# A transformer kernel's layer changes: next layer's weights, position keys and biases prepared inside the last batch of a layer, loops written out, empty tail of the first batch left out

### What does this kernel compute?

```python
for i in range(L):                       # L = 4
    q, k, val = split(h @ W_qkv[i])      # each 4 x 512 x 16 x 64
    kr = (r @ W_r[i]).reshape(s_len, H, DH)
    AC = einsum('bqhd,bkhd->bhqk', q + u, k)
    BD = einsum('bqhd,khd->bhqk', q + v, kr)
    prob = softmax((AC + BD) * inv_sqrt_d)
    vec = einsum('bhqk,bkhd->bqhd', prob, val)
    h = layer_norm(h + vec @ W_o[i], ln1_g[i], ln1_b[i])
    ff = relu(h @ W_ff1[i] + b_ff1[i]) @ W_ff2[i] + b_ff2[i]
    h = layer_norm(ff, ln2_g[i], ln2_b[i])
```

### What does the change do?

In the last batch of layers 0, 1 and 2, window `w` now also does the preparation of pair `w` for the next layer: two DMAs bring its columns of `w_r` and `w_qkv` into a staging buffer, ScalarE and GpSimd split the latter, PE computes the position keys (`position`) and the bias (`biases`) into bank B, and ScalarE and VectorE copy them out. The last pair's bias is done in window 0 of the next layer's first batch. Scores run ahead over the layer's end too. The layer loop is written out on every engine, with counts as constants in place of registers. Batch 0 has no tail, and window 0 has no product of probabilities and values; the memsets of the zeroed buffers go. The weights of the tail are loaded a little later and in two parts.

```diff
+        kr_at = {(0, 5): 0, (1, 6): 1, (2, 6): 2, (3, 6): 3, (4, 6): 4, (5, 5): 5, (6, 5): 6, (7, 6): 7}
+        bias_at = {(1, 2): 0, (2, 4): 1, (3, 4): 2, (4, 4): 3, (5, 3): 4, (6, 3): 5, (7, 4): 6}
+        BIAS_LAST = (0, 3)
+        def rolls(it):
+            return it % B == B - 1 and it < N_IT - 1
 # sync engine
+                def next_weights(it, p):
+                    l, n = it // B + 1, rolled(it, p)
+                    c = slice(p * P, (p + 1) * P)
+                    if n:
+                        sp.wait_ge(s_kr, HP + n)
+                        sp.wait_ge(s_split, 3 + n)
+                    sp.dma_start(stage[:, 0, :], w_r[l][:, c]).then_inc(s_rin, 16)
+                    sp.dma_start(stage[:, 1:4, :], w_qkv[l].rearrange("d (i n) -> d i n", i=3)[:, :, c])\
+                      .then_inc(s_raw, 16)
 # scalar engine, steps of the last batch of a layer
+                        if rolls(it) and after(w, s) in bias_at:
+                            bias_out(l + 1, bias_at[after(w, s)], psB)
+                        if rolls(it) and s == 4:
+                            split_next(it, w)
+                        if rolls(it) and after(w, s) in kr_at:
+                            kr_out(it, kr_at[after(w, s)])
 # vector engine
-                dve.memset(prob_t[:, 1], 0.0).then_inc(s_ca, 1)
-                dve.memset(moved[:], 0.0).then_inc(s_init, 1)
 # tensor engine
-                with pe.Fori(0, L) as l:
-                    for p in range(HP + 1):
...
-                    for b in range(B):
-                        batch(l * B + b, b + 1 < B)
+                for it in range(N_IT):
+                    n, l, more = it, it // B, it + 1 < N_IT
+                    roll = rolls(it)
...
+                        if s % 2 == 0 and i + N_SC < N_IT * NT:
+                            scores(i + N_SC)
...
+                            if w and roll:
+                                pe.wait_ge(s_krr, rolled(it, w - 1) + 1)
+                            project_k(m + 1)
...
+                        if n and (w, s) in out_at:
+                            project_out(n, out_at[w, s])
+                        if s in PV_AT and m:
+                            prob_v(m - 1, PV_AT[s])
...
+                        if roll and (w, s) in bias_at and w > 1:
+                            p = bias_at[w, s]
+                            free_b(m)
+                            pe.wait_ge(s_krr, rolled(it, p) + 1)
...
+                            biases(p, psB)
...
+                        if roll and (w, s) in kr_at:
+                            free_b(m)
+                            if w > 1:
+                                bias_read(l + 1, w - 1)
+                            pe.wait_ge(s_rin, 16 + 16 * (rolled(it, w) + 1))
+                            position(w, stage[:, 0, :], psB)
```

More of the change, by code:

```diff
@@ L318, in sb @@
             return sb_in(own, name, shape, dt)
[L321 to L324, removed]
+        N_PROB = 4
+        AHEAD = 3
+        N_SC = 4
+        NB = NT // 2
+        N_IT = L * B
+        N_W = 9
+        w_hi = sb("w_hi", [P, 3, H * DH], F32R)
+        w_lo = sb("w_lo", [P, 3, H * DH], F32R)
         o_w = sb("o_w", [P, HP, D])
@@ L418, in transformer, with tail_weights, rolled, three_pass @@
         ga = prob[:, 1, :].rearrange("p (b d) -> p b d", b=B)
[L420 to L427, removed]
+        def tail_weights(n):
+            return ((n - 1) // B + 1) * 16 * N_W
+        def rolls(it):
+            return it % B == B - 1 and it < N_IT - 1
+        def rolled(it, p):
+            return it // B * HP + p
+        def three_pass(pe, ps, left_hi, left_lo, m_hi, m_lo):
+            pe.matmul(ps, left_hi, m_hi, start=True, stop=False)
+            pe.matmul(ps, left_hi, m_lo, start=False, stop=False)
+            return pe.matmul(ps, left_lo, m_hi, start=False, stop=True)
         def scale_rows(eng, count, g, b_row, done, dst=y[:]):
@@ L473, in early_loads @@
             load_f2(sp, 0)
-            load_rows(sp, 0)
+            load_rows(sp, 0, range(5))
         def early_pool(pool):
-            for t in (vu_pad[:], v_tok[:, 1], h_tok[:, B * T:, :]):
-                pool.memset(t, 0.0).then_inc(s_zero, 1)
-            pool.memset(rec_row[:], 0.0).then_inc(s_rrow, 1)
+            pool.memset(vu_pad[:], 0.0).then_inc(s_zero, 1)
         modulate_in(nc, sem, bank, ident, h_tok, h_feat, silu_c, sets_in, x, c, wmod,
@@ L536, in spread_rec @@
                                      .to_broadcast([DH, T, P])).then_inc(s_rrow, 16)
[L537 to L546, removed]
-                    for w in range(HP):
[L549 to L582, removed]
-                sp.wait_ge(s_xlo, L * B + 1)
-                sp.wait_ge(s_done, L * B + 1)
+                def tail_loads(it, w):
+                    l = it // B
+                    if it % B == 0 and w == 2:
+                        sp.wait_ge(s_o, it)
+                        load_o(sp, l)
+                    if it % B == 0 and w == 5:
+                        sp.wait_ge(s_f1c, it * FB)
+                        load_f1(sp, l)
+                    if it % B == 0 and w == 6:
+                        sp.wait_ge(s_f2, it)
+                        load_f2(sp, l)
+                    if it % B == 0 and w == 7:
+                        sp.wait_ge(s_hn, it)
+                        load_rows(sp, l, (0, 1))
+                    if it % B == 1 and w == 0:
+                        load_rows(sp, l, (2, 3, 4))
@@ L645, in _ @@
-                with pool.Fori(0, L) as l:
-                    for part in range(3):
-                        n = H * DH
-                        lo, hi = ((qk_lo[:, 0:n], qk_hi[:, 0:n]), (qk_lo[:, n:], qk_hi[:, n:]),
-                                  (vw_lo[:], vw_hi[:]))[part]
-                        pool.wait_ge(s_split_hi, l * 3 + part + 1)
-                        pool.tensor_tensor(lo, w_raw[part], hi.bitcast(F32), ALU.subtract)\
-                            .then_inc(s_split, 1)
-                    k_low(l * B, 0)
-                    for b in range(B):
-                        batch(l * B + b, b - 1 if b else pool.snap(prev, min_val=0, max_val=B), b + 1 < B)
-                    pool.reg_mov(prev, B - 1)
@@ new lines, in _ @@
+                for part in range(3):
+                    pool.wait_ge(s_split_hi, part + 1)
+                    pool.tensor_tensor(w_lo[:, part], w_raw[part], w_hi[:, part].bitcast(F32), ALU.subtract)\
+                        .then_inc(s_split, 1)
+                k_low(0)
+                for it in range(N_IT):
+                    n = it
+                    for w in range(HP):
+                        m = it * HP + w
+                        if m + 1 < N_IT * HP:
+                            k_low(m + 1)
+                        if n and w == 2:
+                            root(2 * n - 1)
+                            pool.wait_ge(s_w, tail_weights(n))
+                            scale_rows(pool, 2 * n - 1, 0, 1, s_z)
+                        if n and w == 5:
+                            root(2 * n)
+                            scale_rows(pool, 2 * n, 2, 3, s_hn)
+                            residual(n)
+                        if rolls(it):
+                            split_next(it, w)
@@ new lines, in kr_out @@
+                def kr_out(it, p):
+                    act.wait_ge(s_kr, HP + rolled(it, p) + 1)
+                    act.activation(kr_feat[:, p, :], psB[:], ACT.Copy).then_inc(s_krr, 1)
+                for p in range(HP + 1):
+                    if p < HP and p % 2 == 0:
+                        act.wait_ge(s_kr, p + 1 if p < HP - 2 else HP)
+                        act.activation(kr_feat[:, p, :], psS[p % 2][:], ACT.Copy).then_inc(s_krc[0], 1)
+                    if p >= 1:
+                        bias_out(0, p - 1, bias_bank[(p - 1) % 2])
+                    if p == 3:
+                        act.wait_ge(s_raw, 32)
+                    if 3 <= p < 6:
+                        act.activation(w_hi[:, p - 3], w_raw[p - 3], ACT.Copy).then_inc(s_split_hi, 1)
@@ L706, in batch @@
+                q_high(0)
+                for n in range(T):
+                    v_out(0, n, v_first[n])
+                for i in range(AHEAD):
+                    exponential(i)
+                for it in range(N_IT):
+                    n, l = it, it // B
                     for j in range(NT):
                         w, s = j // 8, j % 8
-                        if j + AHEAD < NT or more:
-                            exponential(it, j + AHEAD)
+                        i, m = it * NT + j, it * HP + w
+                        more = it + 1 < N_IT
+                        if i + AHEAD < N_IT * NT:
+                            exponential(i + AHEAD)
@@ new lines, in k_high @@
+                def k_high(m):
+                    dve.wait_ge(s_k, m + 1)
+                    if m:
+                        dve.wait_ge(s_klo, m)
+                    if m >= B * HP and m // HP % B == 0:
```

(154 more changed lines are left out.)

712 lines of the change are left out of this document (291 added, 421 removed).

### Where does the old version spend its time?

The page is one execution under the profiler, slowest core; times in us unless marked ns, Lnnn a source line. Parts: engine busy times, 40 slices in busy tenths (PEclk is TensorE's granted clock), DMA queues, the critical chain, the costliest instruction groups (busy, mean ns, idle before and its releaser), DMA issues. The chain is left out here.

```text
span 2357.1 us, 47863 instructions
## 1 busy us (share of the span) xinstructions
PE 2159.4 (92%) x14040; PEld 1411.7 (60%) x14040; DVE 1593.6 (68%) x4291; ACT 1427.3 (61%) x3188; POOL 357.9 (15%) x294
## 2 busy tenths in 40 slices
PE   5998999998989999989999999989989999958998
PEld 2665666653656666645565656536656666548997
DVE  6676768775676768666767787757768776753125
ACT  4665767665666666656656666656656666614542
POOL 4111111111111111112201120211111111111000
PEclk9999999998999999989999999989999999989999
DMA  3454545453454555462555555544545554550000
GB/s 84 144 172 153 170 151 173 152 177 112 154 173 154 173 151 174 147 185 84 173 163 158 165 162 162 162 136 140 167 151 171 157 178 143 170 143 1 0 0 19
DMA packets 397240, 330.19 MB, mean 140 GB/s; under 512 B 43560, under 2 KB 393136, under 8 KB 396464
## 3 DMA queue, kind: packets, MB, share of 16 engines
q1 hardware_dynamic: 396976, 327.06, 45.6%
HBM read 191.15 MB, written 135.79 MB: 139 GB/s over the span
## 5 line engine op out<-in xcount | busy, mean ns | idle before, releaser
L685 ACT ACTIVATE prob<-prob,neg_max 128x512 f32<-128x512 f32 x1024 | 735.7, 719 | 592.0 <-DVE neg_max L818 590.0
L818 DVE CUSTOM_DVE_ANT_0 prob<-bank,kr_bias 128x512 f32<-128x512 f32 x1024 | 679.5, 674 | 465.1 <-PE bank L1016 413.0
L1049 PE MATMUL bank<-moved,v_tok 128*64 128x256 f32 x2064 | 531.3, 403 | 21.7 <-DMA moved<-crossing 20.9
L1049 PE MATMUL bank<-prob_t,v_tok 128*64 128x256 f32 x2064 | 531.4, 403 | 0.0
L1049 PEld LDWEIGHTS bank<-moved,v_tok 128*64 128x64 f32 x2064 | 274.0, 143 | 217.4 <-issue 90.8
L619 POOL TENSOR_TENSOR k_lo<-k_sum,k_hi 128x512 fp32r<-128x512 f32 x128 | 164.0, 1281 | 1424.3 <-DVE k_hi L806 1424.3
L1026 PE MATMUL bank<-ident,prob 128*128 128x128 f32 x2048 | 320.4, 280 | 55.0 <-ACT prob_t L692 55.0
L827 DVE STREAM_TRANSPOSE blocks<-prob 128x512 f32<-128x512 f32 x512 | 356.6, 697 | 11.2 <-DMA crossing<-blocks 9.9
L1026 PEld LDWEIGHTS bank<-ident,prob 128*128 128x128 f32 x2048 | 242.1, 142 | 176.8 <-ACT prob_t L692 88.4
L692 ACT ACTIVATE prob_t<-bank 128x512 f32<-128x512 f32 x512 | 296.5, 579 | 51.0 <-PE bank L1026 51.0
L1016 PE MATMUL bank<-k_hi,q_hi 64*128 64x512 f32 x1024 | 256.0, 496 | 22.8 <-DVE q_lo L796 19.4
(11 more groups left out here) (174 smaller groups left out, 2809.0 us busy)
## 6 DMA issues: line engine op xcount, KB each, us to landing
crossing<-blocks SPq DMA_DIRECT2D x256, 512.0 KB, 3.6
moved<-crossing SPq DMA_DIRECT2D x1024, 128.0 KB, 2.7
rec_row<-rec_out SPq DMA_DIRECT2D x256, 128.0 KB, 3.0
rec_out<-rec_t SPq DMA_DIRECT2D x512, 1.0 KB
v_tok<-in_L_attn_W_qkv SPq DMA_DIRECT2D x4, 1024.0 KB, 7.7
o_w<-in_L_attn_W_o SPq DMA_DIRECT2D x5, 512.0 KB, 4.9
f_w<-in_L_attn_W_ff SPq DMA_DIRECT2D x10, 256.0 KB, 3.5
kr_feat<-in_L_attn_W_r SPq DMA_DIRECT2D x4, 512.0 KB, 4.9
```

Source lines behind the costliest of these rows:

```text
L685: act.activation(prob[:, j % N_PROB, :], prob[:, j % N_PROB, :], ACT.Exp, scale=-1.0, bias=neg_max[:, j % N_PROB:j % N_PROB + 1], accum_ou ...
L818: dve.tensor_tensor_reduce(prob[:, j % N_PROB, :], psS[j % N_SC][:], kr_bias[:, 2 * (w % HP) + a, :], -SCALE, 3e38, ALU.add, ALU.min, neg_ ...
L1049: mm = pe.matmul(to, left, right, start=(n == 0), stop=(n == T - 1))
```

### How fast was the old version?

| what | value |
|---|---|
| median of 3 runs | 2360.7 us (2360.36 to 2362.1) |
| the profiled execution's own time | 2359.14 us |
| its span in the trace | 2357.1 us |
| TensorE (PE) busy | 2159.4 us, 92% |
| VectorE (DVE) busy | 1593.6 us, 68% |
| ScalarE (ACT) busy | 1427.3 us, 61% |
| GpSimd (POOL) busy | 357.9 us, 15% |
| mean granted TensorE clock | 0.971 of full speed |

### What did the forecast say?

The prediction took TensorE to bound the kernel within a batch. It summed 39 us (layer changes), 17 (empty tail) and 5 (start) to 61 us, so 2300 us, and predicted 2298 us, range 2275 to 2324.

### Did it help?

Change in run time: -5.7%.

The changed kernel takes 2226.45 us (median of 4 runs, 2224.85 to 2228.6) against 2360.53 for the kernel before, a ratio of 0.9432 (95% interval 0.9416 to 0.9448): 134 us less. Forecast were 2298 us, at the least 2275. The direction was right and the size was less than half of what came.

What follows compares the result with a forecast made beforehand.

Steps and rivals of the forecast that it cites:

- TensorE bounds the batch: Within a batch TensorE was taken as the limit, busy 124.9 of 130 us at full clock; VectorE 97, ScalarE 87.
- The change takes away about 32 us: At each of three layer changes: 43.7 us between scores, where six steps of a flowing batch take 11.3.
- Net, 13 us a change: At each layer change: 32 - 16 - 3 = 13 us gained, 39 us for three.
- The give-back: In a layer's last batch: position keys and biases cost TensorE about 16 us, bank B stalls 3 us.
- The first batch: Its empty tail goes, near 20 us of TensorE in all; 17 us counted, since some uncovers VectorE.
- The start: Before the first position matmul: without the wait for a memset the layer starts about 5 us earlier.
- Ordinary batches unchanged: In batches away from layer changes and the start, the prediction expected no gain.
- Writing out the loops: The layer loop written out on every engine: counted as nothing.
- The strongest way to a slower kernel: Bank B handshakes stop TensorE 3 us twice per widened window (24): 144 us instead of 9, near 2435 us; slower 0.03.

### Why was the prediction wrong?

The main cause of the 134 us is the layer change. With the preparation inside the last batch, the written-out loops and the missing empty tail, but the value projections of ordinary batches and the tail's weight loads placed as in the kernel before, the kernel takes 2259.4 us, 100 us less than before. By the traces 71 of those lie in the three layer changes (a layer's last batch and the one behind it: 275.0 us before, 251.7 so; 276.7 and 252.7; 276.3 and 252.2) and 29 in the start and the first batch. The other 33 us come from two side parts for which the prediction had no term.

- **TensorE bounds the batch: right.** It is busy for 111.5 of 115.6 us of an ordinary batch and for 126.1 of 130.7 in a batch with the preparation. Of the 15.1 us that the preparation adds to the batch 14.7 are TensorE's own time.

- **"The change takes away about 32 us" at each layer change: too small, the first failed step.** It took the stretch from the last scores of a layer to the third pair of the next, 43.7 us, less 11.3 for six steps at the mean rate of a batch. Steps are not equally long. The same six steps at the end of an ordinary batch take 8.56 us, as these scores of the kernel before show:

```profile
407.20 0.50 PE L1016 MATMUL bank<-k_hi,q_hi 64*128 64x512 f32 x2
...
415.76 0.50 PE L1016 MATMUL bank<-k_hi,q_hi 64*128 64x512 f32 x2
```

  And the damage began before the last scores. The granted clock around them, in the kernel before (PEclk is the third from the right):

```profile
core 0: us, PE busy (x) PEld busy (x) DVE busy (x) ACT busy (x) POOL busy (x), PEclk, DMA share, GB/s
518.00:545.00 27.00, 19.83 (x79) 8.74 (x80) 10.35 (x26) 10.01 (x24) 0.00 (x0) 0.75 0.65 198
```

  TensorE stands for a quarter of these 27 us and half of them run at the lower of its two clock levels: the products of probabilities and values start 0.41 to 0.43 us apart there instead of 0.21. The last scores are 1.2 us late already (118.0 us behind those of the batch before, where an ordinary batch with the clock full takes 116.8). That makes 43.65 - 8.56 + 1.2 = 36.3 us at the change itself.

- **"Net, 13 us a change": it was 24.** The give-back was put at 16 us of TensorE and 3 of stalls over bank B, which projections, position keys and biases share. Leaving the preparation out of the changed kernel brings it to 2175.6 us, 50.9 less, 17.0 a change: 16 was about right, and the 3 us of stalls were too much. TensorE does wait 2.2 us a widened batch for copies of position keys and 1.6 ahead of the biases, but about 3.1 us of an ordinary batch's waits, for `q_lo` (the low part of the queries) and for turned probabilities, are gone there, so that idle time grew by 0.4 us only (4.2 to 4.6). Of the 17.0 us 15.1 lie in the last batch, and 36.3 less 15.1 is 21.2 of the 21.7 to 23.5 us by which that batch became shorter. Another 1.6, 1.3 and 0.6 us came in the next layer's first batch with the side parts in their old places, in two of the three with a half-clock stretch that is gone from its window 2. Up to 2 us a change can't be placed line by line.

- **The first batch: 31 us, not 22.** The start gives 5.6 us (first scores at 48.69 instead of 54.28), as forecast. From the first scores of the first batch to its last, where the empty tail is left out, it is 92.2 us instead of 111.6, 19.4 less where 17 was counted: TensorE is busy 20.6 us less (106.1 to 85.6), up to 1.7 of it by a half-clock stretch that is gone, and idle 1.2 us more. The remaining 6.2 us have no term in the prediction: the kernel before loads the tail's weights a second time in layer 0, and that load stalls TensorE as it does in the other layers; the changed kernel skips it (the window behind that batch: 19.5 us before, 13.4 after).

- **Ordinary batches unchanged: the second failed step, 33 us.** The prediction has no term for the moved weight loads and the other places of two value projections. With these two put back in the changed kernel it takes 2259.4 instead of 2226.4 us. One is SyncE's queue. It issues every DMA of the exchange of probabilities in program order, and five loads of rows (norm weights and a bias) stood ahead of the store that starts it. Their issues took about 2.5 us, and the store behind them took 5.2 to 6.2 us to land in the four layers, where it takes 3.5 to 4.1 in an ordinary batch. TensorE then waited 3.0 to 3.5 us for the exchanged probabilities, and that window took 17.1 to 19.5 us where it takes 13.4. Loading them one window later in the kernel before only moved the stall (2356.1 us against 2359.9; the next window rose from 20.1 to between 24.0 and 27.4 us); put between the exchange's two halves, and in two portions, they cost at most 1.2 us. The other is window 2 of a batch (of eight, one for each pair of heads), where TensorE waits 1.1 to 1.3 us for `q_lo` and then 0.9 to 1.1 us for the turned probabilities. The changed kernel puts the eighth value projection into the second gap, and the window falls from 14.9 or 16.6 to 14.0 us. That gain needs the wait ahead of the projection to be gone as well: with the same places but that wait kept in the kernel before, the window took 15.3 us or more, and the kernel 2342.0 us against 2359.5.

- **The clock was not in the sum at all.** From 50 us to 25 us before the end of the layers, by the granted clock that the trace records, the kernel before spends 99 us at the lower level (51 at the three layer changes, 34 in window 2, 14 at the stalls behind the loads), the kernel with the side parts put back 24 us, the changed one none. In the last 25 us, where the layers run out, the clock falls in all three. As an estimate from the 99 us, at half speed at most 50 us were lost to the kernel before, spread over all the terms above. These are some steps of the fifth batch in the kernel before, with the two waits in them, and the same steps in the changed one:

```profile
606.00:616.00 10.00, 7.81 (x44) 4.48 (x42) 7.82 (x23) 6.08 (x15) 4.85 (x4) 0.83 0.62 191
```

```profile
609.32 0.50 PE L1016 MATMUL bank<-k_hi,q_hi 64*128 64x512 f32 x2 [1.30 <-DVE q_lo L796]
...
611.18 1.12 PE L1026 MATMUL bank<-ident,prob 128*128 128x128 f32 x4 [0.89 <-ACT prob_t L692]
```

```profile
550.00:560.00 10.00, 8.77 (x62) 5.38 (x58) 9.05 (x25) 7.01 (x18) 4.56 (x4) 1.00 0.66 196
```

  In the kernel before the clock fell there during the second of the two waits or within 1 us behind it, and the 1.7 us between 14.9 and 16.6 are that: the ten window 2s with a fall take 16.3 to 16.6 us, the six without 14.9 to 15.0. So it doesn't fall each time: the same two waits, 1.16 and 0.90 us, at 456 us leave it full. With the side parts put back it falls in four of twelve such windows, so unbroken layer changes alone do not end it. The Trainium skill, "TensorE: Matmul & The Clock Gate", section "A second HAM failure mode: psum-queue depth-cycling", tells of a kernel in which TensorE idles briefly between groups of matmuls so often that the clock swings between its two levels. The trace agrees: with both gaps in window 2 it swings in some batches, with the second one filled in none.

- **Writing out the loops counted as nothing: nearly right.** Alone it gave 6.7 us (2353.3 against 2359.9), none of it in ordinary batches. TensorE's stand of 3.4 to 4.0 us at the loop's return went, and behind it a wait of 9.7 us showed, for ScalarE and the raw weights that it needed, in place of 2.7 us.

- **The strongest way to a slower kernel,** stalls of TensorE over bank B, did not occur: its waits for position keys ahead of the key projections sum to 6.5 us over all 24 widened windows, none over 1 us.

### What carries over to other kernels?

A break in a pipeline can cost more than the stretch between its two ends: compare whole batches, the one with the break and the one behind it, with a batch that has none, and measure the steady part at the same place of the schedule, not by its mean rate. Price every moved line of a diff by the queue that it stands in; a load that has nothing to do with the critical exchange delayed it here, by its issue ahead of the store and by the store's later landing. When two short waits follow each other on a TensorE that is otherwise full, filling one of them can give more than its length, through the clock: here 0.9 us of a wait gave 17 us in 12 windows, 1.45 us each.

### What did the runs show of the hardware?

- Five DMA issues of about 0.37 us each on SyncE, 2.5 us in all, ahead of a store, and a store that then took 5.2 to 7.6 us to land instead of 3.5 to 4.1, turned into stalls of 3.0 to 4.7 us on TensorE. The exchange is two DMAs in a chain, so a late store delays the second too.
- With the preparation in it a batch grew by 15.1 us, TensorE's busy time by 14.7, ScalarE's by 17.6 and VectorE's by 12.1 (to 95.4 and 99.9 of 130.7 us), and neither of the two delayed TensorE by more than 1 us at a time.
